# A graph-attention kernel: first items in three parts, item scores by superblock, and weight loads with a step

**Profiler page.** The page is one execution under the profiler, slowest core; times in us unless marked ns, Lnnn a source line. Parts: engine busy times, 40 slices in busy tenths (PEclk is TensorE's granted clock), DMA queues, the critical chain, the costliest instruction groups (busy, mean ns, idle before and its releaser), DMA issues.

```text
span 1147.9 us, 49251 instructions
## 1 busy us (share of the span) xinstructions
PE 988.1 (86%) x22888; PEld 492.9 (43%) x22888; DVE 1026.9 (89%) x1503; ACT 1025.3 (89%) x989; POOL 128.8 (11%) x151
## 2 busy tenths in 40 slices
PE   3328989899999989989998999899898989989993
PEld 2113444444444445546444445444454444445441
DVE  7979988999999998999998999999989999999224
ACT  3469999999999999999989999999999999899992
POOL 3001101110111012101110112111011111110000
PEclk8659999999999999999999999999999999999997
DMA  9996788668786788678678778877697677873000
GB/s 217 223 188 103 130 147 141 113 121 148 136 166 116 142 140 162 112 144 142 116 154 149 127 125 158 151 120 133 122 184 129 117 130 140 158 123 65 3 21 10
DMA packets 77917, 150.01 MB, mean 131 GB/s; under 512 B 10960, under 2 KB 11024, under 8 KB 77584
## 3 DMA queue, kind: packets, MB, share of 16 engines
q0 software_dynamic: 65536, 134.23, 67.6%
q1 hardware_dynamic: 12176, 12.63, 3.6%
HBM read 278.94 MB, written 2.13 MB: 245 GB/s over the span
## 4 chain that ended last, share of the span: by engine, by line
PE 38%; DVE 23%; issue 16%; DMA 11%; ACT 10%; POOL 1%; SPq 0%; POOLq 0%; ACTq 0%; DVEq 0%
PE h_ps L802 18%; DVE junk L484 11%; DMA marks<-in_adj_dram 10%; PE den_ps L814 10%; PE act_ps L787 8%; ACT probs L385 7%; DVE dve_ps L562 4%; DVE marks L475 3%; PE dve_ps L787 2%; ACT act_ps L375 2%; DMA ent_sb<-n_L_gnn_entity_embs_dram 1%; PE dve_ps L834 0%; POOL marks L280 0%; DVE y_a L611 0%; DVE y_a L606 0%
## 5 line engine op out<-in xcount | busy, mean ns | idle before, releaser
L484 DVE CUSTOM_DVE_ANT_0 junk<-v_bcast,marks 128x2048 bf16<-128x2048 bf16 (+1 forms) x376 | 585.6, 1606 | 2.1
L802 PE MATMUL h_ps<-probs,ent_sb 128*32 128x512 f32 x4096 | 530.4, 594 | 4.2 <-issue 4.1
L385 ACT ACTIVATE probs<-act_ps,v2k_col 128x1024 f32<-128x1024 f32 x416 | 458.1, 1101 | 48.0 <-PE act_ps L787 47.4
L375 ACT ACTIVATE act_ps<-w_bcast,v_col 128x1024 f32<-128x1024 f32 x416 | 465.0, 1118 | 10.5
L787 PEld LDWEIGHTS act_ps<-shift_diag,marks 128*32 128x32 bf16 x13312 | 241.3, 97 | 318.4 <-issue 165.6
L787 PE MATMUL act_ps<-shift_diag,marks 128*32 128x128 bf16 x13312 | 286.3, 221 | 99.0 <-ACT act_ps L375 47.7
L814 PE MATMUL den_ps<-probs,ones_f 128*32 128x512 f32 x2048 | 281.9, 592 | 1.7 <-issue 1.4
L289 POOL DMA_DIRECT2D marks<-in_adj_dram x120 | 102.8, 861 | 894.8 <-PE act_ps L787 847.9
L802 PEld LDWEIGHTS h_ps<-probs,ent_sb 128*32 128x32 f32 x4096 | 130.8, 110 | 139.1 <-issue 117.0
L475 DVE TENSOR_SCALAR marks<-marks 128x2048 bf16<-128x2048 bf16 x240 | 157.3, 707 | 32.1 <-DMA marks<-in_adj_dram 32.0
L562 DVE TENSOR_SCALAR dve_ps<-w_bcast,nv_col,vk_col 128x1024 f32<-128x1024 f32 x96 | 129.0, 1344 | 24.7 <-ACT probs L388 23.0
(11 more groups left out here) (99 smaller groups left out, 265.6 us busy)
## 6 DMA issues: line engine op xcount, KB each, us to landing
marks<-in_adj_dram POOLq DMA_DIRECT2D x128, 1024.0 KB, 13.5
w_bcast<-w_kept_rows SPq DMA_DIRECT2D x8, 512.0 KB, 11.2
ent_sb<-n_L_gnn_entity_embs_dram SPq DMA_DIRECT2D x4, 512.0 KB, 6.9
probs<-in_x_dram SPq DMA_DIRECT2D x1, 2048.0 KB, 11.0
x_now<-in_x_dram SPq DMA_DIRECT2D x8, 256.0 KB, 9.2
out_dram<-y_b SPq DMA_DIRECT2D x8, 256.0 KB, 7.5
marks<-in_L_gnn_a_dram SPq DMA_DIRECT2D x2, 0.2 KB, 2.3
w_kept_rows<-w_rows SPq DMA_DIRECT2D x1, 32.0 KB, 6.0
```

What stands on the lines that cost most here:

```text
L375: nc.scalar.activation(act_ps[n % 2][:, :], w8_bcast[:, s % 2, :], ACT.Relu, bias=v8_col[:, j:j + 1]).then_inc(act_written, 1)
L385: nc.scalar.activation(probs[:, t % RING, :], act_ps[nth_of_act(u, t) % 2][:, :], ACT.Exp, bias=v2k_col[:, j:j + 1]).then_inc(exp_done, 1)
L484: nc.vector.tensor_tensor_reduce(out=junk[:, n % 2, 0:width], in0=v_bcast[:, first:first + width], in1=marks[slot(g)][:, b, at:at + width] ...
L802: mm = nc.tensor.matmul(h_ps[h * F + k * G:h * F + (k + 1) * G, :], ent_sb[:, j, k * G:(k + 1) * G], probs[:, t % RING, h * HB:(h + 1) * H ...
```

**Starting point.**

| what | before |
|---|---|
| median time | 1149.83 us |
| the profiled execution | 1149.66 us, span 1147.9 us |
| busy: PE, DVE, ACT | 988.1, 1026.9, 1025.3 us |
| row maxima (L484, DVE) | 376, 585.6 us |
| tiles written by DVE (L562) | 96, 1344 ns each |
| marks times diagonals (L787, PE), to ACT's banks | 13312, 286.3 us busy |
| loads of marks (POOL queue) | 128 of 1024 KB, 134.23 MB, 67.6% of the DMA engines' span |
| packets under 512 B | 10960 of 77917 |

**Reference program.**

```python
Wh, We = item_embs @ W, entity_embs @ W                      # 8192 x 64 each
scores = (Wh @ a1)[:, None] + (We @ a2)[None, :]             # 8192 x 8192
e = where(scores > 0, scores, 0.2 * scores)
e = where(adj > 0, e, -9e15)                                 # adj int32, one entry in about 1024 is 1
h = softmax(e, axis=1) @ entity_embs + item_embs
return layernorm(item_embs + elu(h), axis=-1)
```

**Change tried.** Three things. The first superblock is done in three units: block 0 alone (16 tiles), block 1 alone (16 tiles), then blocks 2 and 3; in the two short units ScalarE writes all tiles. The item scores are computed for 1024 items at a time, each superblock during the one before; the first is spread over the partitions by TensorE, the others by a scattered store to DRAM and a broadcast load. A tile is made of every eighth of 1024 entities, so that entity rows come in packets of 2 KB; the weights that TensorE takes from the marks then stand 8 elements (16 bytes) apart. Besides, the case of items without any mark is no longer computed by VectorE: the denominators begin at a tiny constant and the sums at that constant times the mean entity, which one more TensorE product per unit puts there.

```diff
+    UNITS = [range(0, 1), range(1, 2)] + [range(g, g + UC) for g in range(UC, NS * NC, UC)]
+    def by_dve(u):
+        return BY_DVE if len(UNITS[u]) == UC else ()
-    ent_tiles = ent.rearrange("(t p) f -> p t f", p=P)
+    ent_rows = ent.rearrange("(c p t) f -> p c t f", p=P, t=HT)      # HT = 8
...
-            sp.dma_start(x_all, x_rows).then_inc(x_all_loaded, 16)
+            sp.dma_start(x_now[:, :, :], x_rows[:, 0:NB, :]).then_inc(x_loaded, 16)
...
+            def spread_w8(s):
+                rows = w8_kept_rows[s * NB:(s + 1) * NB, :]
+                sp.wait_ge(w8_ready_col, s)
+                sp.dma_start(rows.rearrange("b p -> p b"), w8_col[:, s * NB:(s + 1) * NB],
+                             allow_slow_non_contiguous=True).then_inc(w8_kept, 16)
...
-            def w_of_items():
-                dve.wait_ge(x_all_loaded, 16)
-                chained(nc.vector.tensor_tensor(x_prod, x_all, wa[:, 0, :, :].broadcast_to([P, N // P, F]), ALU.mult),
-                        pro_dve, 5)
-                chained(nc.vector.tensor_reduce(w_col[:, :], x_prod, AX.X, ALU.add), pro_dve, 6)
+            def w_of_first():
+                dve.wait_ge(x_loaded, 16)
+                chained(nc.vector.tensor_tensor(y_a[:, :, :], x_now[:, :, :], wa[:, 0, :, :].broadcast_to([P, NB, F]),
+                                                ALU.mult), pro_dve, 5)
+                chained(nc.vector.tensor_reduce(w_col[:, 0:NB], y_a[:, :, :], AX.X, ALU.add), pro_dve, 6)
...
-        BY_ACT = 5, 7, 9, 11, 13, 15
+        BY_ACT = 3, 5, 7
...
-                chained(nc.vector.tensor_scalar(e_flag[:, :, :], e_a[:, :, :], 0.0, None, ALU.is_equal), epi_step, n + 4)
-                chained(nc.vector.tensor_tensor(e_b[:, :, :], e_a[:, :, :], e_flag[:, :, :], ALU.add), epi_step, n + 5)
...
-                chained(nc.vector.tensor_tensor(y_b[:, :, :], mean_ent[:, :, :].broadcast_to([P, NB, F]),
-                                                rows_of(e_flag[:, :, :]), ALU.mult), epi_step, n + 11)
-                chained(nc.vector.tensor_tensor(y_a[:, :, :], y_a[:, :, :], y_b[:, :, :], ALU.add), epi_step, n + 12)
...
+                if n == NB - 1:
+                    guard(0)
+            guard(1)
+            for u in range(1, NU):
                 period(u)
...
-                        at = t % CT * P + k * G
+                        at = t % CT // HT * HC + k * G * HT + t % HT
                         mm = nc.tensor.matmul(bank[k * G:(k + 1) * G, b * P:(b + 1) * P],
-                                              marks[slot(g)][:, b, at:at + G], shift_diag[:, u % 2, b, :],
+                                              marks[slot(g)][:, b, at:at + (G - 1) * HT + 1:HT], shift_diag[:, u % 2, b, :],
...
+                    nc.tensor.matmul(dve_ps[:, 0:HB], ones_f[0:1, :], mean_ent[0:1, :, :].broadcast_to([1, NB, F]),
+                                     start=True, stop=True, skip_group_check=True)
...
-                nc.scalar.activation(v_bcast[:, m * HB:(m + 1) * HB], wide_ps[m % NW], ACT.Copy, scale=UNIT)\
+                part = v_bcast[:, m // 2 * HC:(m // 2 + 1) * HC].rearrange("p (n t) -> p t n", t=HT)
+                nc.scalar.activation(part[:, m % 2 * HN:(m % 2 + 1) * HN, :],
+                                     wide_ps[m % NW].rearrange("p (t n) -> p t n", t=HN), ACT.Copy, scale=UNIT)\
```

More of the change, by code:

```diff
@@ L60, in gat_resnorm_kernel, with first_tile, tiles, sb_of @@
     COPY_AT = 2
[L62 to L82, removed]
+    def first_tile(u):
+        return UNITS[u][0] * CT
+    def tiles(u):
+        return len(UNITS[u]) * CT
+    def sb_of(u):
+        return UNITS[u][0] // NC
+    def part_of(u):
+        return u if u < KMAX else (u - KMAX) % 2
+    def parts(s):
+        return 2 if s else KMAX
+    def is_last(u):
+        return part_of(u) == parts(sb_of(u)) - 1
+    def last_unit(s):
+        return KMAX - 1 + 2 * s
+    def unit_of(g):
+        return g if g < UC else g // UC + 1
+    def pieces(u):
+        return tiles(u) * 3 // 2
+    def by_dve(u):
+        return BY_DVE if len(UNITS[u]) == UC else ()
+    DVE_TILES = [first_tile(u) + t for u in range(NU) for t in by_dve(u)]
+    ACT_TILES = [n for n in range(NG * CT) if n not in DVE_TILES]
+    def pieces_by(u, step):
+        last = tiles(u) + 2
+        if u + 1 < NU:
+            loads = [0.97 if m in TURN_AT else 2.0 for m in range(HOLD, last)]
+            done = sum(loads[0:max(0, step - HOLD)]) / sum(loads)
+            return int(pieces(u) * done + 0.5) if step < last else pieces(u)
         if step <= HOLD:
             return 0
-        return min((step - 1) // 2 * 3 + (step - 1) % 2, int(1.85 * (step - HOLD))) if step < UT + 1 else PV
+        return min((step - 1) // 2 * 3 + (step - 1) % 2, int(1.85 * (step - HOLD))) if step < last - 1 else pieces(u)
     x_rows = x.rearrange("(p n) f -> p n f", p=P)
@@ L114, in gat_resnorm_kernel @@
         x_now = sb("x_now", [P, NB, F], fp32)
+        x_next = sb("x_next", [P, NB, F], fp32)
+        wa = sb("wa", [P, 2, 1, F], fp32)
         y_a = sb("y_a", [P, NB, F], fp32)
@@ L118, in gat_resnorm_kernel @@
         h_first = sb("h_first", [P, NB, F], fp32)
[L119 to L122, removed]
+        den_both = sb("den_both", [P, KMAX, NB], fp32)
+        weight = sb("weight", [P, KMAX, NB], fp32)
+        wd = sb("wd", [P, KMAX, NB], fp32)
+        wr = sb("wr", [P, KMAX, NB, 1], fp32)
         e_low = sb("e_low", [P, 1, NB], fp32)
-        e_diff = sb("e_diff", [P, H, NB], fp32)
+        e_diff = sb("e_diff", [P, KMAX, NB], fp32)
         ident_f = sb("ident_f", [P, P], fp32)
         ident_b = sb("ident_b", [P, P], bf16)
-        per_g = sb("per_g", [P, H], fp32)
+        per_g = sb("per_g", [P, 2], fp32)
         ones_f = sb("ones_f", [P, P], fp32)
@@ L139, in gat_resnorm_kernel @@
         e_round = sb("e_round", [P, NB, 1], bf16)
-        e_keep = sb("e_keep", [P, 2 * H, NB, 1], fp32)
+        e_keep = sb("e_keep", [P, 2 * KMAX, NB, 1], fp32)
         vmax_part = sb("vmax_part", [P, 2, NB, 2 * UC], fp32)
@@ L250, in _, with load_next, store @@
             for c in range(NC):
-                sp.dma_start(ent_sb[:, c * CT:(c + 1) * CT, :], ent_tiles[:, c * CT:(c + 1) * CT, :])\
+                sp.dma_start(ent_sb[:, c * CT:(c + 1) * CT, :].rearrange("p (h t) f -> p h t f", h=2),
+                             ent_rows[:, 2 * c:2 * c + 2, :, :])\
                     .then_inc(ent_loaded[c], 16)
-            sp.dma_start(x_all, x_rows).then_inc(x_all_loaded, 16)
[L255 to L264, removed]
+            sp.dma_start(x_now[:, :, :], x_rows[:, 0:NB, :]).then_inc(x_loaded, 16)
+            def load_next(s):
+                sp.dma_start(x_next[:, :, :], x_rows[:, s * NB:(s + 1) * NB, :]).then_inc(x_next_loaded, 16)
+            def spread_w8(s):
[3 more added lines that the diff above has]
+                             allow_slow_non_contiguous=True).then_inc(w8_kept, 16)
+                sp.wait_ge(w8_kept, 16 * s)
+                if s >= 2:
+                    sp.wait_ge(exp_done, (s - 1) * NT)
+                sp.dma_start(w8_bcast[:, s % 2, :], rows.rearrange("(o b) p -> o (b p)", o=1).broadcast_to([P, SB]))\
+                    .then_inc(w8_ready[s % 2], 16)
+            def store(s):
+                sp.wait_ge(epi_step, (s + 1) * NEPI)
+                sp.dma_start(out_rows[:, s * NB:(s + 1) * NB, :], y_b[:, :, :]).then_inc(out_stored, 16)
+            sp.wait_ge(adj_loaded[0][HN - 1], 16)
+            load_next(1)
             for s in range(NS):
@@ L268, in _ @@
                     sp.wait_ge(epi_step, (s - 1) * NEPI + EPI_X)
[L269 to L274, removed]
+                    sp.dma_start(x_now[:, :, :], x_rows[:, s * NB:(s + 1) * NB, :]).then_inc(x_loaded, 16)
+                if s + 1 < NS:
+                    spread_w8(s + 1)
+                if s + 2 < NS:
+                    load_next(s + 2)
+                if s:
+                    store(s - 1)
+            store(NS - 1)
             sp.wait_ge(out_stored, 16 * NS)
@@ L284, in load_columns @@
             def load_columns(g, h, half):
-                u, c = divmod(g, UC)
-                s, side = divmod(u, H)
-                at = (side * UC + c) * QC + h * HC
+                s, c = divmod(g, NC)
+                at = c * QC + h * HC
                 rows = s * NB + half * HN
@@ L301, in _ @@
             pool.wait_ge(pool_const, 6)
-            for h in range(H):
+            for h in range(2):
                 pool.memset(per_g[h * F:(h + 1) * F, h:h + 1], 1.0 / G).then_inc(pool_const, 1)
@@ L317, in _ @@
                     load_rows(g, pair)
-            pool.wait_ge(v_step, 2 * NC)
+            pool.wait_ge(pro_pe, 3)
+            pool.wait_ge(pro_dve, MEAN)
             for h in range(2):
[L320 to L326, removed]
+                for half in range(2):
+                    load_columns(2, h, half)
+            for g in range(SLOTS, NG):
                 for h in range(2):
@@ L330, in _ @@
```

(161 more changed lines are left out.)

158 lines of the change are left out of this document (85 added, 73 removed).

**Outcome.** The kernel now needs 5.5% more time.

The change made the kernel slower: 1216.84 us in the median against 1153.75 us for the kernel before in the same rounds, a ratio of 1.0549 with a 95% interval of 1.047 to 1.0628. The profiled execution has a span of 1220.8 us against 1147.9 us.

A forecast was written before the change was run, and what follows sets the result against it. No engine has room mid-kernel, so only VectorE's work before 140.1 us moves the end: 1149.8 - 11 (earlier start) - 1.7 (zero-row steps) + 3 (small products, scattered stores) = 1140 us, range 1128 to 1195.

The forecast's parts named there:

- the scattered store of the item scores: Scattered stores of the scores, with seventeen small fp32 products on TensorE: predicted to give back about 3 us.
- seventeen small products: Small fp32 products on TensorE, counted with the scattered stores of the scores as giving back about 3 us together.
- everything behind the second diagonals runs at its own pace: After the second unit's diagonals (138.87 us): only what VectorE does before 140.1 us can move the end.
- the weight loads with a step: TensorE weight loads with 16-byte step: if loads double, up to 0.4 us a tile, 13 a unit, about 1250 us.
- The gain ahead of the loop: Before the unit on blocks 2 and 3: less VectorE work, net of additions, starts it some 11 us earlier.
- the scores of the first items: VectorE's scores of all items, 4.43 + 4.42 us: an eighth stays, about 1.5 us at 0.69 a step, saving 7.4.

**Why the prediction was wrong.**

The forecast was 1140 us, 1% faster, with a range up to 1195 us; the kernel took 1216.84 us, 5.5% slower.

- **The main cause is the scattered store of the item scores, which the sum mis-sized.** The forecast gave it, with seventeen small products, about 3 us. The store alone, added to the kernel before, cost 38.4 us (1183.28 against 1144.84 us); as 128 runs of 32 bytes instead of 1024 pieces of 4, it cost 1.75 us (1144.81 against 1143.06 us), within the noise. The forecast gave no reason for so small a term. The cost is a stall of the compute engines: in one window of 5 us VectorE was busy 0.47 us, ScalarE 1.34 us and TensorE 2.85 us while DMA moved 0 GB/s, and the unit in which the store falls takes 73.1 us instead of about 66. With it failed the premise that everything behind the second diagonals runs at its own pace, so that only VectorE's work ahead of 140.1 us could move the end: of the 72.9 us between the two traces 57.6 us lie behind that point. The Trainium skill, "DMA: Bandwidth & Descriptors", section "Rules for kernel authors", says that a strided or non-contiguous last dimension becomes one descriptor per element and should be rearranged; the trace agrees, with packets under 512 bytes going from 10960 to 18240 when seven such stores were added, 1040 for each, against 144 for each as runs of 32 bytes (11968).

- **The step of 16 bytes, which comes from making a tile of every eighth entity, was priced in the wrong place.** The forecast named the weight loads with a step as the strongest way to a slower kernel, with up to 13 us a unit. The loads did grow, from 97 to 145 ns in the mean, but with the store gone a unit took 66.4 us with the step and 65.8 without: 0.6 us. Over the fourteen units that is 8.6 us, while the busy time of these loads is 80.6 us higher in the trace with the step; most of it was hidden. (With the store still in, the traces with and without the step differ by 1.8 us a unit, but they come from rounds some 10 us apart.) What the sum left out is that ScalarE writes the spread entity scores with the same step: sixteen writes grew from 0.617 to 2.74 us each and ended at 49.5 us instead of 22.4, with VectorE waiting 8.9 and 14.8 us for what they delayed. With the step taken out of the changed kernel the diagonals of the first unit begin at 48.1 us instead of 69.2, and those of blocks 2 and 3 at 131.4 us instead of 153.6. The whole step cost 23.8 us (1171.86 against 1148.09 us, both without the scattered store). The Trainium skill, "SBUF — State Buffer", section "Door 1: The DMA port swizzle", speaks of 16-byte lines, where each access that crosses to a new line pays a penalty; a step of 8 bf16 elements lands on a new line each time, and both the ScalarE writes (x4.4) and the weight loads (x1.5) agree. The same note counts a stride of up to 8 bf16 elements as free; at exactly that step it was not free here, and the measurement decides.

- **The gain ahead of the loop was smaller than 11 us.** The forecast let the unit on blocks 2 and 3 start 11 us earlier by less work on VectorE. Without the step it started at 131.4 instead of 138.9 us, 7.4 us earlier; against the two traces of the kernel before with a store added, whose start is that of the kernel before and whose second diagonals begin at 136.5 and 136.4 us, it is 5 us. What the sum lacked is a wait: in the midst of that preparation VectorE must read out the sums of block 0, which TensorE turns only in the next short unit, and it stood 8.3 us there. Splitting a unit moved a hand-over forward into a stretch in which TensorE in turn waited for VectorE's diagonals.

- **Held:** the scores of the first items shrank to 2 x 0.69 us, and units that contain neither store nor step run as before (65.82 against 65.78 us), so a gain or loss ahead of the loop goes to the end unchanged.

The parts add up: store 38.4 us, step 23.8 us, and 3.3 us for the kernel with neither of them (1148.09 against 1144.84 us) are 65.5 us; the measured ratio of 1.0549 is 62.9 us on 1144.84. That the parts nearly meet is no proof of each: the kernel with neither computes the scores of all items ahead, which the changed kernel does not. What the split and the scores by superblock would give with a store in longer runs was not run; from 1178.57 us without the step, less 38.4 us for the store, an estimate is 1140 us, 0.4% faster than before.

**What to carry to other kernels.**

Look at how a DMA is cut, not only at its bytes: a store of 4 KB in 1024 pieces, beside a busy stream of loads, cost 5.5 us each (seven of them 38.4 us) in a kernel in which nothing waited for its data, and in 128 pieces next to nothing. When a layout gets a step, list every instruction that writes or reads in that layout and look for those that stand in a chain with nothing to hide behind; here the sixteen ScalarE writes ahead of the loop cost more (15.9 us between the two traces without the store) than the loads of weights inside it (8.6 us). And when a unit is cut in parts, follow the new hand-overs: an engine that others wait for should not meet a result that is not there yet.

**What the runs showed of the hardware.**

The stall of the scattered store outlasts its data. In the changed kernel all packets of the first store (issued at 182.99 us) were recorded before 189 us, and from 189 to 194.3 us DMA started nothing but one load of instructions. Yet TensorE stood in the midst of a tile, ScalarE on a releaser that the profile calls remote, VectorE on a load of marks of which no packet was left, and they came back between 193.8 and 194.5 us, just ahead of 195.25 us, when SyncE saw the store landed. That load of instructions was slow (share of 16 engines' time, first from 182 to 188 us, then from 188 to 194.3 us: 1.1 us and 3.1 us for one packet each):

```profile
q8 instruction: 1, 0.02, 1.1%
...
q8 instruction: 1, 0.02, 3.1%
```

It is not slow behind every store: behind that of 1022.44 us two such loads took about 1 us each (1.0% of 13 us together), and VectorE still stood 4.91 us for marks. What holds the engines is not shown by these runs; it hangs on the cut of the store, since 128 runs of 32 bytes did not do it.

A stall can also take TensorE's clock with it. Behind the store of 182.99 us, where TensorE paused for 1.6 us, the clock stayed at 1.00. At the store of 466.64 us, where it paused for 3.4 us, it fell (windows of the kernel after: us; busy PE, PEld, DVE, ACT, POOL; clock, DMA share, GB/s):

```profile
470.00:474.00 4.00, 2.63 (x78) 1.74 (x71) 3.53 (x5) 2.00 (x2) 0.05 (x1) 1.00 0.05 4
474.00:478.00 4.00, 0.56 (x11) 0.25 (x10) 0.37 (x1) 1.34 (x2) 3.11 (x3) 0.82 0.25 33
478.00:482.00 4.00, 4.00 (x33) 1.68 (x37) 4.00 (x7) 3.04 (x3) 0.00 (x0) 0.50 0.88 132
```

After 0.56 us of work in 4 us the granted clock is 0.50, the lower level of 1.2 GHz, for the next 4 us, in which only 33 products ran.
